# Score operands in two halves of 64 rows, and the parts of the maxima made on GpSimd, in a three-layer attention kernel

## What was changed

A head's stack now takes 64 rows: 48 of products, two of the class, and three of the maximum at rows 50 to 52. Heads 0 to 3 of a half lie in rows 0 to 63 and heads 4 to 7 in rows 64 to 127. The first pass takes heads 4 to 7 first, the second pass heads 0 to 3 first. Stacks, class rows and maxima are loaded by two transfers each, one for each half of the rows; the register queries `qx`, which GpSimd copied from the stacks, are loaded from DRAM. The register scores of two heads go through one matmul over 128 rows. `split_max` runs on GpSimd in all stages.

```diff
+    G = 64
+    QD = HH // 2
-    MROW = 96
+    MROW = CLS + 2
     KA = MROW
     KB = MROW + 3
+    NA, NB = 3, 2
-    SPLIT_ON_POOL = (CLASS,)
+    SPLIT_ON_POOL = (SELF, CROSS, CLASS)
...
     def max_chunks(g):
+        c = []
+        for r in (1, 0):
+            h = QD * r
+            if k == SELF:
+                c += [("tile0", h), ("tile1", h), ("tile1", h + 2)]
+            if k == CROSS:
+                c += [("window", h + j) for j in range(QD)]
+            if k == CLASS:
+                c += [("full", h + j) for j in range(QD)] + [("reg", h)]
...
-        stk = sb("stk", [P, 2, NH, 2, S], BF16)
-        qx = sb("qx", [P, 2, NH, 32], BF16)
+        stk = sb("stk", [P, 2, 2, QD, 2, S], BF16)
+        qx = sb("qx", [P, 2, 2, QD, 2, 32], BF16)
...
-                sp.dma_start(stk[0:CLS, buf, h0:h0 + HH],
-                             part_scr[u].rearrange("t (d h) s q -> (t d) h s q", d=HD)[:, h0:h0 + HH]
-                             ).then_inc(stack_sem(g), 16)
+                for r in range(2):
+                    sp.dma_start(stk[G * r:G * r + CLS, buf, g % 2],
+                                 part_scr[u].rearrange("t (d h) s q -> (t d) h s q", d=HD)[:, h0 + QD * r:h0 + QD * (r + 1)]
+                                 ).then_inc(stack_sem(g), 16)
+                    if kind(u) == CLASS:
+                        sp.dma_start(qx[G * r:G * r + CLS, buf, g % 2, :, r, 0:REG],
+                                     part_scr[u].rearrange("t (d h) s q -> (t d) h s q", d=HD)[
+                                         :, h0 + QD * r:h0 + QD * (r + 1), 0, 0:REG]).then_inc(stack_sem(g), 16)
...
-                for t in range(NT):
-                    sp.dma_start(stk[MROW:MROW + 3, buf, h0:h0 + HH, 0, P * t:P * (t + 1)],
-                                 m[:, HH * t:HH * (t + 1)]).then_inc(max_ready[g % 2], 16)
+                for r in range(2):
+                    at = G * r + MROW
+                    sp.dma_start(stk[at:at + 3, buf, g % 2, :, 0, :],
+                                 m[:, NT * QD * r:NT * QD * (r + 1)].rearrange("k (j t) q -> k j (t q)", t=NT)
+                                 ).then_inc(max_ready[g % 2], 16)
...
             def second_pass(g, c):
-                u, buf, h = g // 2, (g // 2) % 2, HH * (g % 2) + c
+                u, buf, r, j = g // 2, (g // 2) % 2, c // QD, c % QD
+                rows = slice(G * r, G * r + KB)
...
-                    last = pe.matmul(ps_b[:, i % 2, at:at + b - a], stk[0:KB, buf, h, 1, t * P:(t + 1) * P],
-                                     stk[0:KB, buf, h, 0, a:b], start=True, stop=True)
+                    last = pe.matmul(ps_b[:, i % NB, at:at + b - a], stk[rows, buf, g % 2, j, 1, t * P:(t + 1) * P],
+                                     stk[rows, buf, g % 2, j, 0, a:b], start=True, stop=True)
...
             def first_pass(g, i, chunk):
+                u, buf, r = g // 2, (g // 2) % 2, h1 // QD
+                rows = slice(G * r, G * r + KA)
...
-                if what == "reg":
-                    pe.wait_ge(qx_ready, class_no(g) + 1)
...
-                    return pe.matmul(dst, stk[0:KA, buf, h, 0, t * P:(t + 1) * P], stk[0:KA, buf, h, 1, a:b],
+                    return pe.matmul(dst, stk[rows, buf, g % 2, h % QD, 0, t * P:(t + 1) * P],
+                                     stk[rows, buf, g % 2, h % QD, 1, a:b],
```

More of the change, by code:

```diff
@@ L44, in layer_kernel @@
     NM = NT * HH + 2
+    NSMALL = 10
+    NA, NB = 3, 2
     RING = 12
@@ L191, in max_chunks @@
         k = kind(g // 2)
[L192 to L198, removed]
+        c = []
[7 more added lines that the diff above has]
+                c += [("full", h + j) for j in range(QD)] + [("reg", h)]
+        return c
     chunk_base = {}
@@ L275, in layer_kernel @@
         mt = sb("mt", [3 * NM, 2, P], BF16)
-        px = sb("px", [P, HH, NT, XC])
+        px = sb("px", [P, QD, NT, 2, XC])
         otx = sb("otx", [P, 2, XC])
@@ L295, in layer_kernel @@
         cls_t = sb("cls_t", [4 * B * NT, P], BF16)
-        ps_a = ctx.enter_context(nc.psum_tensor("ps_a", [P, 3, 512], F32))
-        ps_b = ctx.enter_context(nc.psum_tensor("ps_b", [P, 2, 512], F32))
+        ps_a = ctx.enter_context(nc.psum_tensor("ps_a", [P, NA, 512], F32))
+        ps_b = ctx.enter_context(nc.psum_tensor("ps_b", [P, NB, 512], F32))
         ps_v = ctx.enter_context(nc.psum_tensor("ps_v", [P, 2, S], F32))
@@ L384, in stack_count @@
                 if live(gg // 2):
-                    total += 16 * (1 + (2 if kind(gg // 2) == CLASS else 0))
+                    total += 16 * (2 + (6 if kind(gg // 2) == CLASS else 0))
             return total
@@ L391, in max_count @@
                 if live(gg // 2):
-                    total += 16 * (NT + 1 if kind(gg // 2) == CLASS else NT)
+                    total += 16 * (4 if kind(gg // 2) == CLASS else 2)
             return total
@@ L447, in class_rows @@
                     c = cls_scr[2 * s:2 * s + 2, NT * bb:NT * bb + NT, :].rearrange("k t q -> k (t q)")
-                    c = c.unsqueeze(1).broadcast_to([2, HH, S])
-                    sp.dma_start(stk[CLS:CLS + 2, buf, h0:h0 + HH, s, :], c).then_inc(stack_sem(g), 16)
+                    c = c.unsqueeze(1).broadcast_to([2, QD, S])
+                    for r in range(2):
+                        sp.dma_start(stk[G * r + CLS:G * r + CLS + 2, buf, g % 2, :, s, :], c).then_inc(stack_sem(g), 16)
             def max_rows(g):
-                u, h0, buf = g // 2, HH * (g % 2), (g // 2) % 2
+                u, buf = g // 2, (g // 2) % 2
                 wait_cleared(sp, "max_rows", g)
@@ L457, in max_rows @@
                 m = max_scr[g, 0:3 * n].rearrange("(k m) q -> k m q", k=3)
-                for t in range(NT):
-                    sp.dma_start(stk[MROW:MROW + 3, buf, h0:h0 + HH, 0, P * t:P * (t + 1)],
-                                 m[:, HH * t:HH * (t + 1)]).then_inc(max_ready[g % 2], 16)
-                if kind(u) == CLASS:
-                    c = m[:, NT * HH:].rearrange("k a c -> k (a c)").rearrange("k (h r) -> k h r", h=HH)
-                    sp.dma_start(qx[MROW:MROW + 3, buf, h0:h0 + HH, :], c).then_inc(max_ready[g % 2], 16)
+                for r in range(2):
+                    at = G * r + MROW
+                    sp.dma_start(stk[at:at + 3, buf, g % 2, :, 0, :],
+                                 m[:, NT * QD * r:NT * QD * (r + 1)].rearrange("k (j t) q -> k j (t q)", t=NT)
+                                 ).then_inc(max_ready[g % 2], 16)
+                    if kind(u) == CLASS:
+                        sp.dma_start(qx[at:at + 3, buf, g % 2, :, r, :],
+                                     m[:, NT * HH + r].rearrange("k (j c) -> k j c", j=QD)
+                                     ).then_inc(max_ready[g % 2], 16)
             def store_parts(u):
@@ L500, in _ @@
                     for k in range(2):
-                        sp.dma_start(qx[CLS + k:CLS + k + 1], qx_cls[0:1, k]).then_inc(small_in, 16)
+                        for r in range(2):
+                            at = G * r + CLS + k
+                            sp.dma_start(qx[at:at + 1].rearrange("p b a j s c -> p (b a j) s c")[:, :, r, :],
+                                         qx_cls[0:1, k]).then_inc(small_in, 16)
                 if live((g + 1) // 2):
@@ L558, in first_pass @@
                     pe.wait_ge(stack_sem(g), stack_count(g))
-                if what == "reg":
-                    pe.wait_ge(qx_ready, class_no(g) + 1)
-                if no >= 3:
-                    pe.wait_ge(max_taken, no - 2)
-                bank = ps_a[:, no % 3, :]
+                if no >= NA:
+                    pe.wait_ge(max_taken, no - NA + 1)
+                bank = ps_a[:, no % NA, :]
                 def part(dst, h, t, a, b, start):
-                    return pe.matmul(dst, stk[0:KA, buf, h, 0, t * P:(t + 1) * P], stk[0:KA, buf, h, 1, a:b],
+                    return pe.matmul(dst, stk[rows, buf, g % 2, h % QD, 0, t * P:(t + 1) * P],
+                                     stk[rows, buf, g % 2, h % QD, 1, a:b],
                                      start=start, stop=True, skip_group_check=True)
@@ L572, in first_pass @@
                     for j in range(4):
-                        last = part(bank[:, P * j:P * (j + 1)], h0 + h1 + j, 0, 0, P, False)
+                        last = part(bank[:, P * j:P * (j + 1)], h1 + j, 0, 0, P, False)
                 elif what == "tile1":
@@ L577, in first_pass @@
                     for j in range(2):
-                        last = part(bank[:, S * j:S * (j + 1)], h0 + h1 + j, 1, 0, S, False)
+                        last = part(bank[:, S * j:S * (j + 1)], h1 + j, 1, 0, S, False)
                 elif what == "window":
@@ L583, in first_pass @@
                         a = t * (S - WW)
-                        last = part(bank[:, WW * t:WW * (t + 1)], h0 + h1, t, a, a + WW, False)
+                        last = part(bank[:, WW * t:WW * (t + 1)], h1, t, a, a + WW, False)
```

(56 more changed lines are left out.)

10 lines of the change are left out of this document (4 added, 6 removed).

## The computation

```python
# x: [8, 256, 128], ctx: [8, 256, 128]; each block adds to x
# 1 causal:  scores = q k / sqrt(8), keys j <= i, softmax, @ v
# 2 window:  q from layernorm(x), k and v from ctx, keys |i - j| <= 64, softmax, @ v
# 3 classes: sim = mean over heads of cos(q, q_g); pos = (sim rescaled to 0..1 over all tokens) > 0.9
#            a token sees the first 5 tokens (registers) and the keys of its own class;
#            a register's output is the mean of attention over both classes
```

## Baseline

| what | value |
|---|---|
| time, median of 3 runs | 529.95 us (527.9 to 530.71) |
| span of the profiled execution | 529.1 us |
| busy share of the span: PE, DVE, ACT, POOL | 82%, 71%, 55%, 33% |
| stretch 150 to 300 us (causal and window): PE, DVE busy | 130.48, 127.32 us of 150 |
| stretch 400 to 500 us (class): PE, DVE busy | 96.75, 77.69 us of 100 |
| chain that ended last: PE, DMA, issue, DVE, POOL | 42%, 19%, 12%, 11%, 8% |

### Its profile

One profiled execution on the slowest core, in us unless ns is written; L12 is line 12 of the kernel. 1 busy time (PEld: TensorE's weight loads), 2 busy tenths in 40 slices (PEclk: granted clock), 3 DMA queues, 4 the chain that ended last, 5 costly groups with the idle time before them and its releaser, 6 DMA issues.

```text
span 529.1 us, 13604 instructions
## 1 busy us (share of the span) xinstructions
PE 433.9 (82%) x4921; PEld 296.0 (56%) x4921; DVE 377.0 (71%) x971; ACT 290.0 (55%) x659; POOL 172.4 (33%) x331
## 2 busy tenths in 40 slices
PE   5367989998998888888888886525499998999996
PEld 3145656665665656666656664311266665766653
DVE  3366788777786798898898884376367776877842
ACT  2104756766665647656665565320166665766773
POOL 8702364223332454564555456210101010010100
PEclk9988999999999999999999999755669999999998
DMA  3584335442453334553455421502113231323100
GB/s 104 157 170 115 68 91 123 105 115 61 96 124 93 67 91 99 127 140 98 105 135 128 93 62 35 120 0 64 34 39 65 48 76 37 78 45 77 38 24 13
DMA packets 56278, 44.41 MB, mean 84 GB/s; under 512 B 10018, under 2 KB 53396, under 8 KB 53908
## 3 DMA queue, kind: packets, MB, share of 16 engines
q1 hardware_dynamic: 56212, 43.54, 35.7%
HBM read 22.96 MB, written 20.55 MB: 82 GB/s over the span
## 4 chain that ended last, share of the span: by engine, by line
PE 42%; DMA 19%; issue 12%; DVE 11%; POOL 8%; ACT 5%; SPq 3%; ACTq 0%; POOLq 0%; DVEq 0%
PE ps_v L612 9%; DMA stk<-part_scr 8%; PE ps_b L547 8%; PE ps_a L566 7%; POOL pr L1099 6%; DMA stk<-cls_scr 5%; DMA max_scr<-mt 4%; DVE nm L896 3%; PE bench L667 2%; PE bench L700 2%; ACT pr L838 2%; PE bench L668 2%; PE bench L639 1%; SPq L459 1%; PE ps_a L580 1%
## 5 line engine op out<-in xcount | busy, mean ns | idle before, releaser
L896 DVE TENSOR_REDUCE nm<-ps_a 128x2 f32<-128x512 f32 (+2 forms) x368 | 222.2, 637 | 59.5 <-PE ps_a L566 58.4
L838 ACT ACTIVATE pr<-ps_b 128x384 f32<-128x384 f32 (+1 forms) x384 | 196.2, 528 | 79.3 <-PE ps_b L547 75.9
L566 PE MATMUL ps_a<-stk 96*128 96x256 bf16 (+2 forms) x768 | 135.0, 267 | 8.1 <-DMA stk<-cls_scr 8.0
L547 PE MATMUL ps_b<-stk 99*128 99x256 bf16 (+2 forms) x768 | 134.8, 259 | 4.8 <-ACT pr L838 4.4
L612 PE MATMUL ps_v<-pr,vv 128*32 128x256 f32 (+2 forms) x1536 | 89.5, 351 | 8.6 <-POOL pr L1099 7.9
L566 PEld LDWEIGHTS ps_a<-stk 96*128 96x128 bf16 x768 | 73.7, 102 | 34.3 <-DMA stk<-cls_scr 12.1
L1099 POOL TENSOR_SCALAR_AFFINE_SELECT pr<-pr 128x256 f32<-128x256 f32 (+1 forms) x128 | 65.0, 538 | 50.0 <-ACT pr L838 49.9
L547 PEld LDWEIGHTS ps_b<-stk 99*128 99x128 bf16 x768 | 64.1, 99 | 26.5 <-ACT pr L838 11.7
L612 PEld LDWEIGHTS ps_v<-pr,vv 128*32 128x32 f32 x1536 | 41.5, 110 | 37.7 <-POOL pr L1099 11.5
L1093 POOL TENSOR_SCALAR_AFFINE_SELECT pr<-pr 128x1024 f32<-128x1024 f32 x32 | 35.1, 1098 | 83.8 <-ACT pr L838 83.8
L777 ACT ACTIVATE mt<-bench 48x128 bf16<-48x128 bf16 (+1 forms) x48 | 12.9, 269 | 65.0 <-PE bench L639 64.9
(11 more groups left out here) (141 smaller groups left out, 537.6 us busy)
## 6 DMA issues: line engine op xcount, KB each, us to landing
stk<-part_scr SPq DMA_DIRECT2D x48, 384.0 KB
part_scr<-parts SPq DMA_DIRECT2D x48, 192.0 KB, 3.1
part_scr<-parts SPq DMA_DIRECT2D x48, 128.0 KB, 2.4
part_scr<-parts SPq DMA_DIRECT2D x48, 64.0 KB, 2.0
stk<-max_scr SPq DMA_DIRECT2D x96, 6.0 KB
out_dram<-xr SPq DMA_DIRECT2D x8, 128.0 KB, 3.7
xr<-in_x_dram SPq DMA_DIRECT2D x1, 896.0 KB, 5.7
max_scr<-mt SPq DMA_DIRECT2D x32, 12.0 KB
```

What stands on the lines that cost most here:

```text
L547: last = pe.matmul(ps_b[:, i % 2, at:at + b - a], stk[0:KB, buf, h, 1, t * P:(t + 1) * P], stk[0:KB, buf, h, 0, a:b], start=True, stop=True)
L566: return pe.matmul(dst, stk[0:KA, buf, h, 0, t * P:(t + 1) * P], stk[0:KA, buf, h, 1, a:b], start=start, stop=True, skip_group_check=True)
L838: act.activation(pr[:, i % RING, 0:wd], ps_b[:, i % 2, 0:wd], ACT.Exp, scale=SCALE).then_inc(exp_done, 1)
L896: dve.tensor_reduce(dst, src, AX.X, ALU.max, negate=True).then_inc(max_taken, 1)
```

## Measured

The edit cost 23.8% of the run time.

The kernel takes 665.09 us, the median of 4 runs (652.11 to 674.96), against 530.33 us before. The ratio is 1.2381, with a 95% interval from 1.2269 to 1.2493.

A forecast was written before the change was run, and what follows sets the result against it. The prediction took TensorE to bound the kernel nearly everywhere, with VectorE close behind in the window stretch. Its terms summed as 530 - 8 - 15 - 13 + 16 + 8 = 518 us, between 496 and 548.

The forecast's parts named there:

- the term for changes of shape: Around 224 mask matmuls: entering and leaving each costs half of 0.14 us, 31 us lost, 8 counted.
- The split on GpSimd: Split made behind GpSimd's masking, TensorE waiting early in the next slot: 0.5 us a half, 16 us lost.
- The credit: VectorE loses the split, 1.6 us in each of 32 halves; perhaps a quarter of 51 us counts, 13 us saved.
- Side by side: Neighbouring matmuls of both passes overlap: 8 us counted of 14 in the class stage, 15 us in the other stages.
- The transfers: Class stage gets more transfers: one reason to count 8 us of the overlap's 14; no price of its own.
- strongest way to slower: Every shape step costs 0.14 us: 63 us instead of 31, some 35 outlasting slack, near 545 us; slower overall 0.35.

## Looking back

### Why the prediction was wrong

The kernel was forecast at 518 us and took 665.1, 135 us more than before. The main cause is the 64-row shape of the score matmuls amid work that stays at 128 rows, and the lower TensorE clock that came with it; the split on GpSimd made it worse. The kernel before with nothing changed but its operands moved into 64 rows took 600.8 us instead of 528.2, 73 us more. The changed kernel with the split put back on VectorE took 601.0 us, so the split is worth the other 64 us there, though moved alone in the kernel before it cost 19. And with the mask matmuls brought to 64 rows as well, so that most changes of shape are gone, the changed kernel took 583.3 us (an edit that also lets the masks run beside the other pass).

The step that failed is the term for changes of shape, of which 8 us were counted, together with the clock that every term took over from the kernel before. The runs showed 39 us at nearly full clock for those changes in the causal and window stages, and a clock of 0.66 instead of 1.00 in the window stage, which grew by 82 us.

**The price of a change of shape.** The prediction took 0.14 us for a step between shapes from the kernel before, half of that for the new ones, 31 us for 224 mask matmuls, and counted 8 of it, because TensorE had idle time to spare. The trace shows 0.10 us for each step: mask and scores start 0.27 us apart instead of 0.16 to 0.17. For two steps at 224 masks that makes 45 us. Little of it was absorbed: in the causal stage of the changed kernel 96 masks with two steps make 19 us, and the stage grew by 18 us at full clock. With operands in 64 rows and nothing else the causal and window stages together grew by 39 us at a clock of 0.97 and more; in the window stage, where 128 masks make 26 us, it was 15, so there some of it did fall into idle time.

**The clock.** The granted clock of the window stage was 1.00 before and 0.66 after, that is, with two levels the engine spent about two thirds of the stage at 1.2 GHz (0.68 of it at half and 0.32 at full speed make 0.66); the stage grew from 155 to 237 us. At half clock a mask matmul took 0.50 us instead of 0.34. The clock fell at waits of 1.3 to 1.7 us for the split on GpSimd, six times, for 18 to 35 us each, and TensorE was busy for all but 1 us of that time. Such waits alone don't do that: in the kernel before with the split on GpSimd TensorE waited no less for it (17 us in the window stage, against 13); the clock also fell six times, but rose again after 4 to 5 us, and the stage kept 0.94. Nor does the 64-row shape alone, in that stage: without those waits and with nothing side by side it kept 0.97. Together they gave 0.66, and 64-row operands in halves without the split on GpSimd 0.83, in one execution that fell once, amid busy time, and stayed at half for 121 us. So a wait can start a fall, and the 64-row shape goes with falls that last. In the class stage of the kernel before with 64-row operands the clock stayed at half for some 60 us after the idle units, where it had risen within 20 before.

**The split on GpSimd.** It was charged with 16 us for waits and credited with 13 us for VectorE, 3 us in sum. Moved alone in the kernel before, it cost 19 us: TensorE's waits for it grew by 22 us, a sum near the forecast. The credit was wrong. VectorE lost 14 us of work in the window stage and the stage grew by 21 us; in the kernel before TensorE had waited for the split on VectorE once, for 2.0 us, so there was little to win. In the changed kernel, putting the split back took off 64 us: the window stage's clock rose from 0.66 to 0.83 with it.

**Side by side.** The mechanism was right, and larger than forecast: matmuls of the two passes start 10 ns apart, and the four of a position in the class stage take 0.24 us instead of 0.44, where a saving of 0.11 had been counted. The forecast made 15 us of it in the causal and window stages and 8 in the class stage. No run shows such a gain in a stage's length: with the masks in 64 rows and the split back, the window stage took 157 us against 155 before, and the class stage 168 us against 150, at clocks of 0.95 and 0.83 instead of 1.00 and 0.95.

**The transfers.** The prediction named more transfers in the class stage as a reason to count less of the overlap and gave them no price of their own. Left out on top of the masks in 64 rows and the split back on VectorE, the loads of the register queries were worth 21 us (556.3 to 535.5), 2 of which the kernel before shows between the two times of measuring; the wait for the stacks in the two profiled executions explains 5, and how the rest divides between the loads and a clock that differs by itself is not shown.

With masks in 64 rows, the split back and these loads left out (a kernel that masks half of the queries in the maxima and has no register queries) the time is 1.4% above the one before by the medians, 535.5 against 528.2 us. So the loss is found again, though its parts don't add up: 82 and 64 us singly, 109 together, then 21 more. The prediction's strongest way to slower, each step at its full 0.14 us, pointed the right way; its 545 us lacked the clock.

What stays open is what about 64-row matmuls keeps the clock low: the pauses at changes of shape, or the rows that aren't used. With masks in 64 rows, which use fewer rows and need fewer changes, the falls of the window stage lasted 5 to 8 us instead of 18 to 35. That speaks for the changes of shape, but the same edit lets more matmuls run side by side. Longer falls remain in the run with 64-row masks and the split back (a clock of 0.88 in the causal stage), where most changes of shape are gone but not those around 128-row tasks.

### What to carry to other kernels

Count the changes of shape before splitting the array: here each full-height matmul between 64-row ones cost 0.10 us twice, and the overlap, 0.20 us a position where nothing stood between, made no stage shorter. Keep an operation that TensorE needs at once off an engine whose program has it stand behind waits on others. Look at the granted clock after each change, and at how long each fall lasts: behind waits of the same length it lasted 4 to 5 us in one kernel and 18 to 35 us in the other, and the stage lost more by that than by the waits.

### What the runs showed of the hardware

A step between 64-row and 128-row matmuls took 0.10 us at full clock, and the profile counts it as busy time of TensorE; a step between 96 and 128 rows showed no such pause (starts 0.16 us apart). A busy share near 100% didn't mean full clock: with operands in 64 rows TensorE was busy all the time from 440 to 480 us and stood at 1.2 GHz. Issuing a transfer of 1.9 KB in pieces of 10 bytes held SyncE's queue for 0.31 to 0.43 us in 29 cases of 32 and for 1.15 to 1.87 us in three; a stack of 192 KB took 0.32 to 0.44 us to issue in most cases and up to 1.60 us, so the long issues are not shown to come from the small pieces.
